# Turning the quantized hidden activations by token tiles, in PSUM banks of their own

### What does this kernel compute?

```python
x = x + 0.5 * _L0_ffn_ref(_layernorm(x), ...)     # mixture of experts
x = x + _L0_attn_ref(_layernorm(x), ...)          # retention
x = x + 0.5 * _L0_ffn_ref(_layernorm(x), ...)
x = x + 0.5 * _L1_ffn_ref(_layernorm(x), ...)     # FP4 feed-forward
x = x + _L1_attn_ref(_layernorm(x), ...)          # differential attention
x = x + 0.5 * _L1_ffn_ref(_layernorm(x), ...)

def _L1_ffn_ref(x, w_gate, w_up, w_down):         # 128 -> 352 -> 128
    def fp4_quant_dequant(x):                     # blocks of 16 along the last dimension
        ...
        scale = jnp.maximum(jnp.max(jnp.abs(xb), axis=-1, keepdims=True) / 6.0, 1e-12)
        idx = jnp.searchsorted(_MID, jnp.abs(xb / scale))
        return (_GRID[idx] * jnp.sign(xb) * scale).reshape(shape)
    def fp4_linear(x, w):
        return jnp.einsum('bsk,nk->bsn', fp4_quant_dequant(x), fp4_quant_dequant(w))
    h = jax.nn.silu(fp4_linear(x, w_gate)) * fp4_linear(x, w_up)
    return fp4_linear(h, w_down)
```

### What was edited?

The turned h gets two PSUM banks of its own (6 and 7), one for each tile of 128 tokens, instead of three shared ones. hq is padded to 384 channels with zeros, so a tile is turned in three full chunks, copied by one ScalarE operation of 384 columns, and multiplied by the down weights, whose missing 32 rows are zeroed. The padding is written once by two memsets. In row 3 hq, the down product, the add and the output DMA go tile by tile; the last tile's product goes to another bank.

```diff
@@ -1205,7 +1205,7 @@
         super().__init__(nc, env, ctx, "fp4")
         self.weights = weights
         self.g_bank, self.u_bank, self.x_bank, self.o_bank = env.banks[2], env.banks[3], env.banks[4], env.banks[0]
-        self.h_banks = (env.banks[2], env.banks[3], env.banks[4])
+        self.h_banks = (env.banks[6], env.banks[7])
         self.ln = Norm(self, env, parts=False, turns=False)
         self.QX, self.QH = (
             Quantizer(self, name, CT * n // BLK, self.OWN, factor=(name == "x"), act=(name == "h"))
@@ -1215,11 +1215,13 @@
         self.SG = self.sb("silu", [P, CT, INTER])
         self.UP = self.sb("up", [P, CT, INTER])
         self.H = self.sb("h", [P, CT, INTER])
-        self.HQ = self.sb("hq", [P, CT, INTER])
-        self.HT = self.sb("hq_turned", [P, 3, CN])
+        self.HQ = self.sb("hq", [P, CT, 3 * P])
+        self.HT = self.sb("hq_turned", [P, CT, 3 * P])
         self.xt_done = self.sem("xt_done")
         self.gu_ready = self.sem("gu_ready")
         self.gu_read = self.sem("gu_read")
+        self.padded, self.hq_first = self.sem("padded"), self.sem("hq_first")
+        self.moe_added = weights.moe.added
         self.h_done, self.own_h_done = self.sem("h_done"), self.sem("own_h_done")
         self.h_turned = self.sem("h_turned")
         self.ht_done = self.sem("ht_done")
@@ -1258,10 +1260,8 @@
         self.QX.wait_out(pe, c)
         if c == 0:
             pe.wait_ge(self.weights.copied, self.weights.COPIED)
-        elif c % 2:
+        else:
             pe.wait_ge(self.xt_done, c)
-        else:
-            pe.wait_ge(self.ht_done, 3 * c)
         for j in range(CT):
             ins = pe.transpose(self.x_bank[:, j * P:(j + 1) * P], self.XQ[:, j, :], self.env.ident)
         ins.then_inc(self.x_turned, 1)
@@ -1274,12 +1274,9 @@
     def pe_gate_up(self, pe, c, j):
         if j == 0:
             pe.wait_ge(self.xt_done, c + 1)
-            if c % 2 == 0:
-                wait(pe, self.ht_done, 3 * c)
         for n, bank in enumerate((self.g_bank, self.u_bank)):
             k = 2 * (CT * c + j) + n
-            if j or c % 2:
-                pe.wait_ge(self.gu_read, k - 1)
+            wait(pe, self.gu_read, k - 1)
             pe.matmul(bank[:, 0:INTER], self.XT[:, j * P:(j + 1) * P], self.env.wguT[:, n, :],
                       start=True, stop=True).then_inc(self.gu_ready, 1)
 
@@ -1306,45 +1303,68 @@
     def any_hdivide(self, eng, c):
         self.QH.divide(eng, c, self.blocks(self.H))
 
+    def dve_pad(self, dve):
+        dve.memset(self.HQ[:, :, INTER:], 0.0)
+        dve.memset(self.env.wdT[KT[2]:, 2, :], 0.0).then_inc(self.padded, 1)
     def any_hq(self, eng, c):
-        wait(eng, self.h_turned, 3 * c)
-        self.QH.out(eng, c, self.blocks(self.HQ))
-
-    def pe_turn_h(self, pe, c):
-
-        self.QH.wait_out(pe, c)
-        if c % 2:
-            pe.wait_ge(self.ht_done, 3 * c)
+        wait(eng, self.h_turned, CT * c)
+        eng.wait_ge(self.QH.step, self.QH.grid_at(c, 2))
+        last = c == 3
+        for tiles in ((0, 1), (1, 2)) if last else ((0, CT),):
+            a, b = tiles
+            n = INTER // BLK
+            ins = eng.tensor_tensor(self.HQ[:, a:b, 0:INTER].rearrange("p t (b k) -> p t b k", k=BLK),
+                                    self.QH.q[:, a * n:b * n, :].rearrange("p (t b) k -> p t b k", t=b - a),
+                                    self.QH.per_block(self.QH.sc)[:, a * n:b * n, :]
+                                    .rearrange("p (t b) k -> p t b k", t=b - a), ALU.mult)
+            ins.then_inc(self.hq_first if last and a == 0 else self.QH.step, 1)
+    def pe_turn_h(self, pe, c, j):
+        if c == 0 and j == 0:
+            pe.wait_ge(self.padded, 1)
+            pe.wait_ge(self.moe_added, 4)
+        if c == 3 and j == 0:
+            pe.wait_ge(self.hq_first, 1)
         else:
-            pe.wait_ge(self.gu_read, 2 * CT * (c + 2))
-            pe.wait_ge(self.xt_done, c + 2)
+            self.QH.wait_out(pe, c)
+        wait(pe, self.ht_done, CT * (c - 1) + j + 1 if c else 0)
         for n in range(3):
-            for j in range(CT):
-                ins = pe.transpose(self.h_banks[n][0:KT[n], j * P:(j + 1) * P],
-                                   self.HQ[:, j, n * P:n * P + KT[n]], self.env.ident)
-            ins.then_inc(self.h_turned, 1)
+            ins = pe.transpose(self.h_banks[j][:, n * P:(n + 1) * P], self.HQ[:, j, n * P:(n + 1) * P],
+                               self.env.ident)
+        ins.then_inc(self.h_turned, 1)
 
     def act_ht(self, act, c):
-        wait(act, self.out_ready, c)
+        for j in range(CT):
+            act.wait_ge(self.h_turned, CT * c + j + 1)
+            wait(act, self.out_ready, CT * (c - 1) + j + 1 if c else 0)
+            act.activation(self.HT[:, j, :], self.h_banks[j][:, 0:3 * P], ACT.Copy).then_inc(self.ht_done, 1)
+    def out(self, c, j):
+        return (self.x_bank if CT * c + j == 4 * CT - 1 else self.o_bank)[:, j * P:(j + 1) * P]
+    def pe_down(self, pe, c, j):
+        wait(pe, self.added, c)
+        pe.wait_ge(self.ht_done, CT * c + j + 1)
         for n in range(3):
-            act.wait_ge(self.h_turned, 3 * c + n + 1)
-            act.activation(self.HT[0:KT[n], n, :], self.h_banks[n][0:KT[n], 0:CN], ACT.Copy)\
-                .then_inc(self.ht_done, 1)
-
-    def pe_down(self, pe, c):
-        wait(pe, self.added, c)
-        pe.wait_ge(self.ht_done, 3 * (c + 1))
-        for j in range(CT):
-            for n in range(3):
-                ins = pe.matmul(self.o_bank[:, j * P:(j + 1) * P], self.HT[0:KT[n], n, j * P:(j + 1) * P],
-                                self.env.wdT[0:KT[n], n, :], start=(n == 0), stop=(n == 2))
+            ins = pe.matmul(self.out(c, j), self.HT[:, j, n * P:(n + 1) * P],
+                            self.env.wdT[:, n, :], start=(n == 0), stop=(n == 2))
         ins.then_inc(self.out_ready, 1)
 
     def dve_add(self, dve, c):
-        dve.wait_ge(self.out_ready, c + 1)
+        dve.wait_ge(self.out_ready, CT * (c + 1))
         x = self.env.X[:, tiles_of(c), :]
         dve.scalar_tensor_tensor(x, self.o_bank[:, 0:CN].rearrange("p (t d) -> p t d", t=CT), 0.5, x,
                                  ALU.mult, ALU.add).then_inc(self.added, 1)
+    def dve_add_tile(self, dve, c, j):
+        dve.wait_ge(self.out_ready, CT * c + j + 1)
+        x = self.env.X[:, tile_at(c, j), :]
+        dve.scalar_tensor_tensor(x, self.out(c, j), 0.5, x, ALU.mult, ALU.add)\
+            .then_inc(self.added, 1)
 
 
 class Differential(Stage):
@@ -1724,13 +1744,16 @@
         fp4.pe_gate_up(pe, 1, 0)
         fp4.pe_gate_up(pe, 1, 1)
         self.pe_keep(pe, 1, 16)
-        fp4.pe_turn_h(pe, 0)
-        pe.wait_ge(moe.added, 4)
+        fp4.pe_turn_h(pe, 0, 0)
+        fp4.pe_turn_h(pe, 0, 1)
         self.pe_keep(pe, 1, 2)
-        fp4.pe_down(pe, 0)
+        fp4.pe_down(pe, 0, 0)
+        fp4.pe_down(pe, 0, 1)
         self.pe_keep(pe, 5, 16)
-        fp4.pe_turn_h(pe, 1)
-        fp4.pe_down(pe, 1)
+        fp4.pe_turn_h(pe, 1, 0)
+        fp4.pe_turn_h(pe, 1, 1)
+        fp4.pe_down(pe, 1, 0)
+        fp4.pe_down(pe, 1, 1)
         diff.pe_turn(pe, 0)
         diff.pe_project(pe, 0)
         self.pe_keep(pe, 5, 4)
...
@@ -2056,6 +2083,7 @@
         moe.dve_weigh(dve, f + 15)
         fp4w.QD.dve_power(dve, 0)
         fp4w.QD.dve_grid(dve, 0)
+        fp4.dve_pad(dve)
         n = len(moe.units)
         for g in range(f + 16, n - 2):
             moe.dve_gate(dve, g)
@@ -2145,7 +2173,8 @@
         fp4.dve_add(dve, 2)
         fp4.QH.dve_grid(dve, 3)
         fp4.any_hq(dve, 3)
-        fp4.dve_add(dve, 3)
+        fp4.dve_add_tile(dve, 3, 0)
+        fp4.dve_add_tile(dve, 3, 1)
 
 
 
@@ -2203,10 +2232,12 @@
         self.load.sp_load(sp)
         self.fp4w.sp_load(sp)
         out = self.out.rearrange("(t p) d -> p t d", p=P)
-        for c in (2, 3):
-            sp.wait_ge(self.fp4.added, c + 1)
-            sp.dma_start(out[:, tiles_of(c), :], self.env.X[:, tiles_of(c), :]).then_inc(self.written, 16)
-        sp.wait_ge(self.written, 32)
+        sp.wait_ge(self.fp4.added, 3)
+        sp.dma_start(out[:, tiles_of(2), :], self.env.X[:, tiles_of(2), :]).then_inc(self.written, 16)
+        for j in range(CT):
+            sp.wait_ge(self.fp4.added, 4 + j)
+            sp.dma_start(out[:, tile_at(3, j), :], self.env.X[:, tile_at(3, j), :]).then_inc(self.written, 16)
+        sp.wait_ge(self.written, 48)
 
 
 def build(nc, d, out):
```

More of the change, by code:

```diff
@@ L1761, in pe_program @@
         self.pe_keep(pe, 5, 20)
-        fp4.pe_turn_h(pe, 2)
+        fp4.pe_turn_h(pe, 2, 0)
+        fp4.pe_turn_h(pe, 2, 1)
         self.pe_keep(pe, 5, 2)
-        fp4.pe_down(pe, 2)
+        fp4.pe_down(pe, 2, 0)
+        fp4.pe_down(pe, 2, 1)
         self.pe_keep(pe, 5, 9)
-        fp4.pe_turn_h(pe, 3)
+        fp4.pe_turn_h(pe, 3, 0)
+        fp4.pe_turn_h(pe, 3, 1)
         self.pe_keep(pe, 5, 2)
-        fp4.pe_down(pe, 3)
+        fp4.pe_down(pe, 3, 0)
```

(1 more changed line is left out.)

### Where does the old version spend its time?

One profiled execution on the slowest core, in us unless ns is written; L12 is line 12 of the kernel. 1 busy time (PEld: TensorE's weight loads), 2 busy tenths in 40 slices (PEclk: granted clock), 3 DMA queues, 4 the chain that ended last, 5 costly groups with the idle time before them and its releaser, 6 DMA issues.

```text
span 247.5 us, 3264 instructions; the slowest of 8 cores (245.0 to 247.5 us)
## 1 busy us (share of the span) xinstructions
PE 188.8 (76%) x1050; PEld 137.7 (56%) x1050; DVE 185.7 (75%) x430; ACT 112.4 (45%) x233; POOL 70.1 (28%) x80
## 2 busy tenths in 40 slices
PE   0897979896949685868785997599887039969974
PEld 0765857895937464757664897344553014435443
DVE  4887899688886736455699666987858998988781
ACT  2783765584622756275442475154213403124421
POOL 3134489765220102034345744310021000110000
PEclk9997999999788997697999999779999759997998
DMA  4997000000000000000000000000000000000000
GB/s 99 260 303 266 1 3 1 0 0 3 0 0 4 0 0 1 3 1 0 0 4 0 0 0 3 0 0 0 4 1 0 0 0 0 3 0 0 0 23 21
DMA packets 4129, 6.21 MB, mean 25 GB/s; under 512 B 528, under 2 KB 2960, under 8 KB 4112
## 3 DMA queue, kind: packets, MB, share of 16 engines
q1 hardware_dynamic: 4112, 6.00, 8.3%
HBM read 5.74 MB, written 0.26 MB: 24 GB/s over the span
## 4 chain that ended last, share of the span: by engine, by line
DVE 25%; PE 15%; issue 4%; ACT 4%; POOL 2%; DVEq 0%; ACTq 0%
PE bank L1283 4%; PE bank L1575 3%; PE bank L1339 3%; DVE diff_value_products L1483 2%; DVE diff_products L1437 2%; DVE diff_a L1491 2%; DVE diff_scores L1444 2%; DVE moe_gated L621 2%; DVE moe_act L631 2%; PE bank L94 1%; POOL moe_act_lo L648 1%; ACT fp_hq_turned L1331 1%; DVE fp_hq L1122 1%; DVE fp_h_power L1108 1%; DVE fp_h_v L1105 1%
## 5 line engine op out<-in xcount | busy, mean ns | idle before, releaser
L648 POOL TENSOR_TENSOR moe_act_lo<-moe_act,moe_act_hi 128x256 fp32r<-128x256 f32 (+1 forms) x53 | 48.8, 928 | 67.1 <-ACT moe_act_hi L642 67.1
L94 PE MATMUL bank<-moe_xh,fc1h 128*128 128x256 f32 (+1 forms) x106 | 37.2, 351 | 11.2 <-DVE moe_act L621 5.5
L1575 PE MATMUL bank<-identb 128*128 128x512 bf16 x147 | 37.6, 398 | 10.0 <-DVE diff_value_products L1483 10.0
L609 ACT ACTIVATE moe_gelu<-bank,small 128x256 f32<-128x256 f32 (+1 forms) x53 | 28.3, 534 | 28.8 <-PE bank L96 28.8
L621 DVE SCALAR_TENSOR_TENSOR moe_gated<-bank,small,moe_gelu 128x256 f32<-128x256 f32 (+1 forms) x47 | 26.0, 554 | 15.0 <-ACT moe_gelu L609 14.3
L95 PE MATMUL bank<-moe_xh,fc1l 128*128 128x256 f32 (+1 forms) x106 | 35.4, 334 | 0.0
L96 PE MATMUL bank<-moe_xl,fc1h 128*128 128x256 f32 (+1 forms) x106 | 35.2, 332 | 0.0
L642 ACT ACTIVATE moe_act_hi<-moe_act 128x256 fp32r<-128x256 f32 (+1 forms) x53 | 24.9, 474 | 16.6 <-DVE moe_act L631 16.6
L94 PEld LDWEIGHTS bank<-moe_xh,fc1h 128*128 128x128 f32 x106 | 21.9, 207 | 15.3 <-issue 12.4
L1575 PEld LDWEIGHTS bank<-identb 128*128 128x128 bf16 x147 | 14.8, 102 | 26.4 <-DVE diff_value_products L1483 10.6
L631 DVE SCALAR_TENSOR_TENSOR moe_act<-moe_gated,small,bank 128x256 f32<-128x256 f32 (+1 forms) x47 | 25.8, 554 | 4.3 <-issue 1.6
(11 more groups left out here) (238 smaller groups left out, 346.6 us busy)
## 6 DMA issues: line engine op xcount, KB each, us to landing
load_fc<-in_fc1T SPq DMA_DIRECT2D x2, 640.0 KB, 9.7
load_attn<-in_attnW SPq DMA_DIRECT2D x1, 576.0 KB, 13.1
ret_rope<-in_rope SPq DMA_DIRECT2D x1, 512.0 KB, 11.1
load_fc<-in_fc2T SPq DMA_DIRECT2D x1, 448.0 KB, 11.3
load_fc<-in_fc1T SPq DMA_DIRECT2D x1, 384.0 KB, 6.5
fp4w_gate_up<-in_wgu SPq DMA_DIRECT2D x1, 384.0 KB, 9.9
load_fc<-in_fc2T SPq DMA_DIRECT2D x1, 320.0 KB, 9.6
X<-in_x SPq DMA_DIRECT2D x2, 128.0 KB, 3.2
```

The lines of the kernel that those rows point to most:

```text
L94: pe.matmul(out, w_hi, x_hi, start=start, stop=False, skip_group_check=skip)
L609: act.activation(self.GS[:, g % self.GATES, 0:u.w], self.g_bank(g), ACT.Gelu, bias=self.env.b1[:, u.slot, 1:2]).then_inc(self.gelu_done, 1)
L648: pool.tensor_tensor(self.AL[:, g % self.RING, 0:w], self.A[:, g % self.ACTS, 0:w], self.AH[:, g % self.RING, 0:w].bitcast(F32), ALU.subtr ...
L1575: pe.matmul(self.env.banks[bank][:, 0:4 * P].rearrange("p (k n) -> p k n", k=4), ident, ident.unsqueeze(1).to_broadcast([P, 4, P]), start= ...
```

### How fast was the old version?

| quantity | value |
|---|---|
| median of 3 runs | 249.85 us |
| the profiled execution's own time | 249.32 us |
| its span on the slowest core | 247.5 us |
| spans of the 8 cores | 245.0 to 247.5 us |
| VectorE busy | 185.7 us (75%) |
| TensorE busy, filler included | 188.8 us (76%) |
| ScalarE busy | 112.4 us (45%) |
| share of the chain that ended last: VectorE, TensorE, ScalarE | 25%, 15%, 4% |
| output DMA, issue to landing (median of two) | 1.9 us |

### What happened to the run time?

New time over old: 0.9965, so close to no change.

The changed kernel took 248.73 us (median of 7 runs, 248.34 to 248.82) beside 249.66 us of the kernel before (7 runs, 249.07 to 250.08). The ratio is 0.9965, with a 95% interval of 0.9949 to 0.9982: faster by about 0.9 us. The profiled execution took 248.77 us, its span is 247.0 us. In some executions, of whatever kernel, the cores of one die run longer at a lower granted clock; the medians and ratios in this document are of the other executions.

A forecast was written before the change was run, and what follows sets the result against it. Each row's output was taken to hang on a chain over VectorE, TensorE and ScalarE. Gains 0.4 + 0.2 + 0.9 less 0.2 for memsets make 1.3, so 249.85 becomes 248.6 us, 8 times in 10 between 247.4 and 249.6.

The forecast's parts named there:

- Row 1: Row 1's down product: one copy of 384 columns per tile lets it begin near 183.75 instead of 184.17, gain 0.4 us.
- Rows 0 and 2: Rows 0 and 2: an earlier add lets the next grid step begin earlier, gain 0 to 0.15 us each, 0.2 together.
- Row 3: Last row: halved hq starts the down product 0.75 us earlier, a one-tile add saves 0.13; gain 0.9 us.
- Nothing for the output: End of row 3: half of the output is sent earlier, for which no gain was counted.
- The memsets: Two memsets on VectorE that write the padding: a cost of at most 0.2 us against the gains.
- The rival with the clock: TensorE's clock halves under rows 1 and 3's downs, each costing 1.6 us, ending at 251.8; any slower end had chance 0.09.

### Why was the prediction near, and where it was wrong?

The prediction was 248.6 us, from 249.85; measured were 248.73 us beside 249.66, a ratio of 0.9965 (0.9949 to 0.9982). A row is one pass of the FP4 step over one sequence of two tiles; row 3 is the last, and hq is its quantized h. The main cause of the gain is the shorter chain from hq to the added output: 1.43 us over the four rows on the slowest core, 0.88 of them in row 3, where nothing else runs. The main cause of its being no larger is the two memsets that write the padding, which cost 1.48 us there, where at most 0.2 had been put down. With the memsets moved into a wait of VectorE, and nothing else changed, the kernel took 247.6 us, a ratio of 0.992. That 248.6 came within 0.2 us is luck in part: the gain was put at 1.3 us and is 0.93, the memsets cost 1.28 more than was put down, and 0.33 and 0.27 that were not counted made up for some of it.

- **Row 1 (forecast 0.4): right.** A tile needs one copy of 384 columns in place of three of 256, and the down product begins 2.17 us after hq instead of 2.55, so 0.38. No grid step of another row waits there on VectorE.
- **Rows 0 and 2 (forecast 0 to 0.15 each): right.** The gains are 0.02 and 0.15. The add comes earlier by more than that, but the rounding on ScalarE ends last and sets the next grid step.
- **Row 3 (forecast 0.9): right in its size.** The down product begins 0.72 earlier after hq and the last add ends 0.16 sooner after that. With the last row left whole (and the memsets in idle time) 0.39 of the 0.72 remained: that much is the turning by tiles, and 0.33 is the halving of hq.
- **Nothing for the output: wrong.** Only 64 KB instead of 128 KB are sent behind the last add, and the end follows it after 1.95 us instead of 2.28. That is 0.33 us more, at the end of the kernel, where a transfer is on the path; with one transfer of 128 KB for the last row put back the end followed after 2.26 to 2.31 us on all cores.
- **The memsets (forecast at most 0.2): wrong, the step that failed.** Their price of at most 0.2 left out what waits behind VectorE. They take 0.28 and delay the next gate by 0.4, and TensorE waits for that gate. Its pause grew from 1.73 to 2.14 us, and afterwards the granted clock fell to 0.50 (from 137 to 140 us on the slowest core), on seven of eight cores. That added 0.65 on the way to row 0, and the shifted low stretch that follows cost another 0.41 in row 0's gate and up product. The kernel before with the two memsets alone took 250.28 us, a ratio of 1.0037. With the pause filled by eight matmuls without use, the 0.65 was gone on all eight cores and the 0.4 stayed: the longer pause is what brought the lower clock, though one core of eight kept its clock through it.
- **The rival with the clock: right in kind, wrong in place.** The way to a slower end that the prediction named had the clock fall to half under the down products of rows 1 and 3, and the time go to 251.8 us. There it was granted in full (1.00 from 170 to 189 us and from 235 us to the end). It fell under the experts' products, some 25 us ahead of row 0's turned x, a stretch that the prediction did not look at.
- **A gain that nobody counted.** Row 2's gate and up product ran in a low stretch on all eight cores of the kernel before, and at full clock on all eight afterwards: 0.27 us. It is not a merit of the shorter rows: with the memsets alone in the kernel before seven of eight cores had it, and with the whole change and the memsets in idle time four. What decides was not tested.

The rows and the transfer gave 1.76 us and the clock in row 2 0.27; the memsets took 1.48. This leaves 0.55 us on the two profiled cores, and the two profiled executions took 249.32 and 248.77 us, as far apart. The medians differ by 0.93: the profiled execution of the kernel before lay 0.34 below its median, that of the changed one 0.04 above. Each time is that of the slowest of eight cores, which differ in one execution (241.7 to 247.0 us in the profiled one of the changed kernel); what sets this scatter was not followed further.

The Trainium skill, in "TensorE: Matmul & The Clock Gate" (section "What's actually happening"), has half rate as the default of TensorE's clock, which activity raises to full rate. The traces agree: on seven of eight cores the clock fell after a longer pause, the granted clock is 0.50 or 1.00 in most of the windows shown (and in between where it changes within one), and a matmul of 512 columns follows the one before it after 0.43 us at 0.50 (starts at 138.91 and 139.34 in the changed kernel) and after 0.23 at 1.00 (136.16 and 136.39 before).

### What carries over to other kernels?

A short operation that is needed once is not free where it stands if another engine waits behind it: look for a place where its engine waits anyway, and put it there. When a delay is priced, follow it to TensorE, and see how long TensorE's pause becomes; a longer pause can cost more in clock than in waiting. At the end of this kernel nothing runs beside the last row, and halving it and its transfer paid 0.8 us there; in rows 0 and 2, where an add that came 0.26 and 0.38 us earlier gained 0.02 and 0.15, less could be won (halving them was not tried).

### What did the runs show of the hardware that was not expected?

Whether a pause costs the clock isn't settled by its length alone. The windows of core 7 in the same execution of the changed kernel:

```profile
134.00:137.00 3.00, 1.02 (x8) 1.05 (x9) 2.87 (x6) 0.34 (x1) 0.37 (x1) 1.00 0.00 0
137.00:140.00 3.00, 2.87 (x18) 2.39 (x17) 2.67 (x6) 1.98 (x5) 2.63 (x3) 1.00 0.00 0
```

On all eight cores TensorE's pause was 1.72 to 1.74 us before the change, and none lost its clock after it; with the change it was 2.13 to 2.17, and seven of eight did. Core 7, with a pause of 2.17, as long as any, kept 1.00, while core 4 with 2.14 fell to 0.50. Nor does it take the longer pause each time: some 4 us ahead of this place TensorE has one of 1.97 to 2.04 us on every core of every kernel, and on one of them, core 3 with the last row left whole, the clock fell right behind it (0.57 from 129 to 132 us), at no cost to the way to row 0 (29.08 us). The cores reach this place at different times (the last grid operation starts between 127.9 and 133.3 us); what decides between them was not tested. A second low stretch came ahead of row 0's gate and up product in every kernel that was run, and where it lay over that product it made up to 0.8 us of difference between cores of one kernel (6.04 to 6.84 with the last row whole). That was left open too.
